# First-layer attention: row maxima with the masks fused in, the latent subtraction on VectorE, and a new order of projections and evictions

## The edit

Four parts, all in the first layer. The latent subtraction moves from GpSimd, where it stood behind two `split_chunk`, to VectorE right behind the maxima. `take_values0(0)` moves on ScalarE from head 7, behind the latent exponentials, to head 6, ahead of them. For the six of seven row units that have 256 keys, the mask is no longer added by a matmul; two `tensor_tensor_reduce` of 128x256 add the mask and take the maximum, in place of one `tensor_reduce` of 128x512. The two first query projections wait for the query weights alone; the key weights have a semaphore of their own.

```diff
-EVICT0_AT = {7: 0, 10: 1, 13: 2}
+EVICT0_AT = {10: 1, 13: 2}
...
-                 "qk": ("wqrep", "wkrep"),
+                 "wq": ("wqrep",),
+                 "wk": ("wkrep",),
...
             split_chunk(0)
             split_chunk(1)
-            pool.wait_ge(lmx_ready, 1)
-            pool.tensor_tensor(lpf, lpf, lat_bc(lmx), ALU.subtract).then_inc(ls_ready, 1)
             split_chunk(2)
             pool.wait_ge(lsum_ready, 1)
             pool.tensor_tensor(lpf, lpf, lat_bc(lsum), ALU.mult).then_inc(lp_ready, 1)
...
-                act.wait_ge(q0_ps, i + 1)
+                act.wait_ge(q0_ps, 3 if i in (1, 2) else i + 1)
...
                 if h == 6:
+                    take_values0(0)
                     act.wait_ge(ls_ready, 1)
                     act.activation(lp, lp, ACT.Exp, scale=SCALEL).then_inc(lexp, 1)
...
-            pe.wait_ge(loaded["qk"], all_of["qk"])
+            pe.wait_ge(loaded["wq"], all_of["wq"])
...
-                mm(o.rearrange("p (h n) -> p h n", h=nh), ident_b,
-                   mask_rows[:, 256 - w:256].unsqueeze(1).to_broadcast([P, nh, w]), stop=False)
+                if qb == 0:
+                    mm(o.rearrange("p (h n) -> p h n", h=nh), ident_b,
+                       mask_rows[:, 256 - w:256].unsqueeze(1).to_broadcast([P, nh, w]), stop=False)
                 for hh in range(nh):
                     last = mm(o[:, hh * w:(hh + 1) * w], qs[:, g, qb * P:(qb + 1) * P],
-                              km[:, G0 * g + nh * half + hh, k0:k0 + w], start=False)
+                              km[:, G0 * g + nh * half + hh, k0:k0 + w], start=qb > 0 and hh == 0)
...
-            for i in range(5):
+            project_qk(0)
+            project_qk(2)
+            pe.wait_ge(loaded["wk"], all_of["wk"])
+            for i in (1, 3, 4):
                 project_qk(i)
...
-                dve.tensor_reduce(mxb[:, g, qb, 2 * half:2 * half + nh],
-                                  bank(n % 2).rearrange("p (h n) -> p h n", h=nh), X, ALU.max).then_inc(mx0_done, 1)
+                if qb == 0:
+                    dve.tensor_reduce(mxb[:, g, qb, 2 * half:2 * half + nh],
+                                      bank(n % 2).rearrange("p (h n) -> p h n", h=nh), X, ALU.max).then_inc(mx0_done, 1)
+                else:
+                    for hh in range(nh):
+                        scores = bank(n % 2)[:, 256 * hh:256 * hh + 256]
+                        last = dve.tensor_tensor_reduce(scores, scores, mask_rows, 1.0, NEG,
+                                                 ALU.add, ALU.max, mxb[:, g, qb, 2 * half + hh:2 * half + hh + 1])
+                    last.then_inc(mx0_done, 1)
...
-                dve.tensor_scalar(lmx[:, :, :], lmx[:, :, :], -CLAMP, None, ALU.max).then_inc(lmx_ready, 1)
+                step(dve.tensor_scalar(lmx[:, :, :], lmx[:, :, :], -CLAMP, None, ALU.max))
+                rows = lp.rearrange("p t h l -> p (t h) l")
+                dve.tensor_tensor(rows, rows, lmx[:, :, :].rearrange("p t h -> p (t h)").unsqueeze(2)
+                                  .to_broadcast([P, T * LH, NLAT]), ALU.subtract).then_inc(ls_ready, 1)
```

More of the change, by code:

```diff
@@ L245, in build @@
             q0_ps q0_hi q0_lo q0_minus q0_la km_dve km_act km_pool v0_cleared v0_ps v0_f rq_ps rq_ready pool_ready rkv_ps rkv_ready rvm_set
-            ls_ps ls_free lmx_ready lsum_ready ls_ready lexp lp_ready lpT_ps lpT_ready lat_ps lat_ready rem_ps rem_ready
+            ls_ps ls_free lsum_ready ls_ready lexp lp_ready lpT_ps lpT_ready lat_ps lat_ready rem_ps rem_ready
             sr0 mx0_done nmT0_ps nmT0_ready sc0 e0 pv0 oT_ready o0_ps o0_taken gz_ready gexp mix_ready
@@ L257, in build @@
          q0_ps, q0_hi, q0_lo, q0_minus, q0_la, km_dve, km_act, km_pool, v0_cleared, v0_ps, v0_f, rq_ps, rq_ready, pool_ready, rkv_ps, rkv_ready, rvm_set,
-         ls_ps, ls_free, lmx_ready, lsum_ready, ls_ready, lexp, lp_ready, lpT_ps, lpT_ready, lat_ps, lat_ready, rem_ps, rem_ready,
+         ls_ps, ls_free, lsum_ready, ls_ready, lexp, lp_ready, lpT_ps, lpT_ready, lat_ps, lat_ready, rem_ps, rem_ready,
          sr0, mx0_done, nmT0_ps, nmT0_ready, sc0, e0, pv0, oT_ready, o0_ps, o0_taken, gz_ready, gexp,
@@ L342, in _ @@
             sp.dma_start(x[:, 0:2, :], x_dram[:, 0:2, :]).then_inc(x_loaded[0], 16)
-            load(sp, "qk", ("wqrep",))
+            load(sp, "wq")
             load(sp, "bqk")
@@ L512, in _ @@
             load(act, "ident")
-            load(act, "qk", ("wkrep",))
+            load(act, "wk")
             load(act, "small")
```

## The program it belongs to

```python
local  = window_attention(q, k, v)            # 16 heads of 8, 128 keys back
scores = where(allowed, q @ k.T * scale, NEG) # softmax over keys, wants row maxima
pooled = x.reshape(B, 64, 8, D).mean(axis=2)
lscores = where(lat_allowed, rq @ rk.T * lscale, NEG)
lattn  = softmax(lscores) @ rv                # 4 heads of 8, 64 latents
gate   = sigmoid(local @ gl_w + remote @ gr_w)
out    = (gate * local + (1 - gate) * remote) @ out_w + out_b
```

## Baseline

| what | us |
|---|---|
| time, median of 3 runs (lowest, highest) | 292.89 (292.40, 293.48) |
| the profiled execution's own time | 294.28 |
| its span, slowest core | 292.4 |
| TensorE busy in the span | 252.7 (86%) |
| VectorE, ScalarE, GpSimd busy | 210.9, 177.0, 160.8 |
| TensorE busy between 33.0 and 42.4 us, granted clock 1.00 | 9.03 of 9.4 |
| TensorE busy between 42.4 and 46.4 us, granted clock 0.74 | 0.23 of 4.0 |
| TensorE busy between 46.4 and 52.3 us, granted clock 0.60 | 5.82 of 5.9 |
| TensorE busy between 52.3 and 62.2 us, granted clock 1.00 | 9.90 of 9.9 |
| one mask matmul of 512 columns, from its start (36.42) to that of the next matmul (36.64) | 0.22 |
| VectorE idle before its row maxima, waiting for TensorE | 12.8 |
| first key and query projections: start; wait for the key weights' load before it | 8.51; 1.24 |

### Profiler output for the unedited kernel

One profiled execution on the slowest core, in us unless ns is written; L12 is line 12 of the kernel. 1 busy time (PEld: TensorE's weight loads), 2 busy tenths in 40 slices (PEclk: granted clock), 3 DMA queues, 4 the chain that ended last, 5 costly groups with the idle time before them and its releaser, 6 DMA issues. The chain is left out here.

```text
span 292.4 us, 7220 instructions; the slowest of 8 cores (288.5 to 292.4 us)
## 1 busy us (share of the span) xinstructions
PE 252.7 (86%) x2858; PEld 185.2 (63%) x2858; DVE 210.9 (72%) x494; ACT 177.0 (61%) x334; POOL 160.8 (55%) x147
## 2 busy tenths in 40 slices
PE   7799886999988776889998778988989999999982
PEld 2345654665434444667756557666888787999981
DVE  5575664437568599999998999665967974668553
ACT  2568925444322473899977786665645568666660
POOL 3244478940000087669999496676504655566562
PEclk9999995999999799899999999999999999999998
DMA  6999844053000000000000004655200000000000
GB/s 152 210 161 173 224 150 143 3 85 61 0 2 0 0 1 3 0 2 2 3 0 2 1 2 146 170 187 151 74 3 0 2 1 3 2 2 4 18 0 20
DMA packets 7490, 15.85 MB, mean 54 GB/s; under 512 B 2048, under 2 KB 4256, under 8 KB 7200
## 3 DMA queue, kind: packets, MB, share of 16 engines
q1 hardware_dynamic: 6320, 10.95, 12.9%
q0 software_dynamic: 432, 3.93, 8.5%
q10 hardware_dynamic: 704, 0.50, 0.9%
HBM read 19.05 MB, written 0.26 MB: 66 GB/s over the span
## 5 line engine op out<-in xcount | busy, mean ns | idle before, releaser
L796 PE MATMUL ps<-region 64*128 64x256 bf16 (+7 forms) x524 | 55.0, 265 | 10.3 <-DVE mxw L1664 6.6
L796 PE MATMUL ps<-masks_b,ident_b 128*128 128x128 bf16 (+2 forms) x285 | 53.4, 297 | 5.0 <-DVE mv L1378 2.7
L504 POOL TENSOR_TENSOR region<-stage,region 128x512 bf16<-128x512 f32 x32 | 37.2, 1167 | 36.2 <-ACT region L772 36.2
L796 PE MATMUL ps<-xh,gu_b 128*128 128x256 bf16 x384 | 48.1, 273 | 0.8 <-DVE stage L1873 0.6
L796 PEld LDWEIGHTS ps<-region 64*128 64x128 bf16 (+3 forms) x524 | 30.3, 98 | 24.6 <-DVE mxw L1664 9.2
L1873 DVE TENSOR_TENSOR stage<-region,ps 128x256 f32<-128x256 f32 x64 | 26.3, 418 | 19.5 <-ACT region L778 17.9
L796 PEld LDWEIGHTS ps<-xh,gu_b 128*128 128x128 bf16 x384 | 36.0, 98 | 5.9 <-DVE stage L1873 2.4
L796 PEld LDWEIGHTS ps<-masks_b,ident_b 128*128 128x128 bf16 x285 | 22.4, 99 | 27.1 <-issue 11.7
L778 ACT ACTIVATE region<-ps 128x256 f32<-128x256 f32 x64 | 24.3, 386 | 16.6 <-PE ps L796 16.3
L1664 DVE TENSOR_REDUCE mxw<-ps 128x2 bf16<-128x512 f32 (+3 forms) x32 | 25.7, 824 | 4.4 <-PE ps L796 4.1
L457 POOL TENSOR_TENSOR stage<-gu_b,csq 128x256 f32<-128x256 f32 x16 | 12.2, 760 | 29.4 <-ACT gu_b L650 29.4
(11 more groups left out here) (223 smaller groups left out, 506.2 us busy)
## 6 DMA issues: line engine op xcount, KB each, us to landing
gu_b<-in_gu POOLq DMA_DIRECT2D x1, 2048.0 KB, 23.0
first_w<-in_gu SPq DMA_DIRECT2D x4, 512.0 KB, 4.0
stage<-in_gu SPq DMA_DIRECT2D x4, 512.0 KB, 4.1
stage<-in_wqkv SPq DMA_DIRECT2D x2, 512.0 KB, 13.5
first_w<-in_down SPq DMA_DIRECT2D x2, 512.0 KB, 4.3
stage<-in_down SPq DMA_DIRECT2D x2, 512.0 KB, 3.9
down_b<-in_down POOLq DMA_DIRECT2D x1, 1024.0 KB, 10.3
wqkv_b<-in_wqkv POOLq DMA_DIRECT2D x1, 768.0 KB, 11.1
```

Of the source, the lines that this page charges most:

```text
L504: pool.tensor_tensor(h1[:, m % 4, 1, :], h1f[:, m % 4, :], h1[:, m % 4, 0, :], ALU.subtract)\
L796: return pe.matmul(o, l, r, start=start, stop=stop, skip_group_check=True)
```

## Measured

The edit saved 0.82% of the run time.

The changed kernel took 290.8 us (median of 4 runs, 290.33 to 291.24) against 292.69 us for the kernel before beside it: a ratio of 0.9918, with a 95% interval of 0.9892 to 0.9945. The profiled execution took 290.33 us and its slowest core spans 288.5 us (292.4 before). Ratios leave out executions in which one die was disturbed. The forecast was 289.0 us.

What follows compares the result with a forecast made beforehand. TensorE was taken to bound the first layer's second half, but for one hole. Gains of 4.0 us up to head 9 and 0.9 behind it, less 1.0 for the clock, gave 3.9 us: 289.0 us, between 287.2 and 291.0.

Steps and rivals of the forecast that it cites:

- With the latent subtraction on VectorE, the stop of TensorE at 42.4 us closes to under 1 us.: First layer, second half: with values taken ahead and the subtraction on VectorE, TensorE's 3.85 us hole shrinks to under 1 us.
- The transposition at head 9 comes at 48.3 us, bound by the load and the third split: 4.0 us.: Latent transposition, 52.35 us before: TensorE waits some 2.3 us for GpSimd's multiplication, until 48.3 us; gain 4.0 us.
- Four mask matmuls behind head 9 are worth 0.9 us.: Behind head 9, on a bound TensorE, four more mask matmuls of 0.22 us fall away: 0.9 us gained.
- The masks dropped earlier vanish.: Up to head 9, dropped mask matmuls only fill waits for ScalarE or vanish in head 9's wait; no gain counted.
- Two fused instructions cost 0.84 us against 0.69 for the reduction.: VectorE, each unit: 0.84 us for the fused pair against 0.69; its idle time covers 24 x 0.15 = 3.6 us.
- A lowered clock behind the new wait costs 1 us.: TensorE after the new wait at head 9: about 1 us set against the gain for a lowered clock.
- The earlier query projections bring next to nothing.: First query projections: 0.6 us earlier, but the first group's keys are masked behind the third projection, so almost no gain.
- Nothing behind this stretch waits for a load or for GpSimd, so the gain reaches the end.: After the first layer's second half: no wait for loads or GpSimd, so the first layer's gain should reach the end.

## Afterwards

### Why the prediction was right in size and wrong in its main step

The measured time, 290.8 us, is in the forecast range (287.2 to 291.0), but the gain is 2.4 us by the ratio (3.1 when measured again) where 3.9 were forecast. That the number came near is in part luck. Of the 4.0 us expected ahead of the transposition at head 9 only about 1.2 came; the 1.0 us set aside for a lowered clock was not needed, since the old slow stretch stayed; and some 0.6 us behind the mix, which nobody had counted, came on top of the 0.9 from the masks. Step by step:

**"With the latent subtraction on VectorE, the stop of TensorE at 42.4 us closes to under 1 us." Wrong; this is the step that failed.** The stop stayed, at 4.24 us on the slowest core (3.85 before). The prediction put no time on VectorE's subtraction, and no rival had GpSimd hold it. The main cause of the measured outcome is that GpSimd's splits held VectorE: while GpSimd ran 2.1 us instructions, VectorE's clamp took 1.71 us and its subtraction 3.09 us, ending about 1.1 us after the second split, and the row maxima that TensorE needed stood behind them. With GpSimd made to wait until the subtraction was done, and again with GpSimd's splits put behind all of the latent work, the same two instructions took 0.17 or 0.18 and 1.22 or 1.23 us on every core, and the stop was 0.8 to 1.2. So the subtraction left GpSimd's queue but not GpSimd's timing. With the subtraction alone put back on GpSimd the kernel took 0.9895 of the time before, with the whole change 0.9893 and 0.9918: no cost can be seen, though the first of these numbers is only known to 0.8%. A trace of this was there before the change: the same clamp took 0.69 us and ended at 40.20 us, with GpSimd's split, where 0.17 is its time undisturbed.

```profile
39.51 0.69 DVE L1495 TENSOR_SCALAR lmx<-lmx 128x16 f32<-128x16 f32 x1
```

```profile
38.04 2.12 POOL L372 TENSOR_TENSOR wqkv_b<-stage,wqkv_b 128x1024 bf16<-128x1024 f32 x1 [3.72 <-DMA stage<-in_wqkv]
```

The Trainium skill, page "SBUF — State Buffer", section "Who interferes with whom", states that a VectorE instruction with two SBUF inputs contends with a GpSimd instruction that reads SBUF, that a `tensor_scalar` in a two-port mode does too, that a `tensor_reduce` never does, and that "Whoever issues first gets the shared pair for the whole instruction". The traces agree with that rule: subtraction 3.09 against 1.23 us, clamp 1.71 against 0.17, and the reduction of 128x1024 at 1.21 or 1.22 us with a split beside it and without. In which mode the clamp ran, no trace shows.

**"The transposition at head 9 comes at 48.3 us, bound by the load and the third split: 4.0 us." Wrong, because the step before it was.** It came at 51.10, 1.25 us earlier than before on the slowest cores, 1.2 in the mean of eight. GpSimd's multiplication was done at 48.58 us, near the forecast; TensorE, which had stood still until 44.95 us and then ran at the lower clock, got there later than that and didn't wait. That this second wait exists was right: with the first stop closed by one wait on GpSimd, TensorE waited 3.18 us there for the multiplication, and the kernel took 0.9967 of the time before, so that closing the first stop in this way gave nothing, and cost some of the gain. Only with all splits behind the multiplication did head 9 come early (46.5 us in the mean), and that kernel, at 0.9902, was no faster than the change, as GpSimd's later work then held VectorE's gate arithmetic.

**"Four mask matmuls behind head 9 are worth 0.9 us." Right.** The time from there to the transposition of the mix, at the end of the layer, fell from 23.35 to 22.5 us. With the fused masks alone it is 22.5 too, and with all but the fused masks 23.4.

**"The masks dropped earlier vanish." Right** up to head 9: with all but the fused masks the kernel is there at 49.9 us, with the whole change at 50.1.

**"Two fused instructions cost 0.84 us against 0.69 for the reduction." Near enough.** In the changed kernel they follow each other at 0.38 to 0.39 us from start to start, 0.77 us a pair, with the accumulator reads hidden in it. Reductions that follow each other start 0.61 us apart, though each is 0.69 us long. So a unit costs VectorE 0.16 us more, where 0.15 was forecast, and its idle time took that: waiting for TensorE before the row maxima it idled 12.8 us, now 3.4 before the fused ones and 4.8 before the plain ones.

**"A lowered clock behind the new wait costs 1 us." Wrong in kind.** No new cost came, since the old one stayed: behind the stop the granted clock was 0.53 in a 6 us window, 0.60 before, and TensorE's work from the transposition of the maxima to head 9 took 6.15 us. With the splits behind the multiplication, where TensorE had stood still for only 0.83 us, the same work took 4.03 us. So the slow stretch costs about 2.1 us on top of the stop, an estimate from these two.

**"The earlier query projections bring next to nothing." Right.** On the slowest cores the projections start at 7.85 us instead of 8.51, but TensorE then waits 1.18 us for the masked keys instead of 0.40, and its first row unit starts at 13.56 us against 13.46. Where the key weights came in time anyway, as on two of the eight cores before, the new order brings that longer wait and nothing else. In the kernel before, three cores ran the ten projection matmuls in 6.0 to 6.3 us instead of 4.53, and in the changed kernel none did; but with the same projections that happened on up to five of the eight cores of the kernels measured beside it (6.2 to 7.1 us), so this is how the loads came and not the change.

**"Nothing behind this stretch waits for a load or for GpSimd, so the gain reaches the end." Right in effect.** No later stretch grew in the mean. The reading was too broad: the kernel before waits 0.90 us for GpSimd where the second attention begins, and still 0.52 us now.

**What the prediction left out** is a gain behind the first layer of some 0.6 us in the mean: the stretch from the mix to the second attention took 30.6 us before, with the granted clock of 75 to 106 us at 0.94 on five cores and 1.00 on three, and 30.0 after, with 1.00 on all eight. The stretch takes about 0.8 us more on every core that has the lower clock. With the fused masks alone no core had it; with the changed kernel traced again one core did, and with all but the fused masks four. That the fused masks bring this gain fits these counts, but each is of one execution, and what decides whether a core has the lower clock was not tested.

### What to carry to other kernels

Moving elementwise work between GpSimd and VectorE doesn't take it out of the other's way: where both read SBUF, price the moved instruction from its start to the end of what the other engine will then be running, plus its own time, and look in the trace for a tiny instruction that takes as long as its neighbour. Before a stop is closed, list the next two things that wait on the same queue; here one load and three splits held heads 7 and 9 in turn, and work put off came back as a longer tail. Work taken off the bound engine behind the last such stop was worth its full duration here, 0.86 us for four matmuls, and ahead of it nothing.

### What was not expected of the hardware

- VectorE's `tensor_scalar` on 128x16 elements, 0.17 us alone, took up to 2.15 us beside a GpSimd instruction of 2.1 us, and ended 0.03 or 0.04 us after it on all 16 cores of the changed kernel's two traces. The 128x1024 `tensor_tensor` took 1.23 us alone and 3.1 beside it; `tensor_reduce` was not touched. The profile counts the time held as busy, not as idle.
- GpSimd was held in its turn, by less: with the splits behind the multiplication a threshold of 1.57 us took 1.81 beside VectorE's gate arithmetic, and a 128x128 product of 0.45 us took 0.77.
- `tensor_tensor_reduce` of 128x256 from PSUM with a bf16 mask in SBUF shows as two instructions, 0.46 us and an accumulator read of 0.14 us, but a pair of them occupies VectorE for 0.77 us, against 0.61 from start to start for 128x512 reductions that follow each other. They did not wait for GpSimd: they kept 0.38 us apart beside the splits.
